# A streamed attention stage whose key band is applied by GpSimd after the exponential

**Trace summary.** How to read it: one execution, slowest core, us unless ns; L and a number is a source line. 1 busy time by engine, 2 the same in 40 slices (tenths; PEclk the granted TensorE clock), 3 DMA queues, 4 the chain that set the end, 5 groups by cost and what they waited for, 6 DMA issues and landing times. The chain is left out here.

```text
span 2497.2 us, 50402 instructions
## 1 busy us (share of the span) xinstructions
PE 2093.1 (84%) x20550; PEld 1659.9 (66%) x20550; DVE 1431.1 (57%) x3461; ACT 817.1 (33%) x1312; POOL 730.0 (29%) x939
## 2 busy tenths in 40 slices
PE   3888888699995999987999979887887877588887
PEld 2566656588884677766888857565665665367666
DVE  3655564455553445546777747457899997333333
ACT  0333333322221333332222212232344443344343
POOL 1434444201111222215565623223444443000000
PEclk7988888899997999997999978795798998699999
DMA  4000000000002000001100010000000000100000
GB/s 133 6 19 19 19 23 23 18 1 1 1 1 72 6 19 36 23 23 68 35 18 35 18 47 1 1 18 5 6 6 23 31 14 18 43 1 26 21 17 21
DMA packets 29994, 56.98 MB, mean 23 GB/s; under 512 B 4800, under 2 KB 10443, under 8 KB 28750
## 3 DMA queue, kind: packets, MB, share of 16 engines
q1 hardware_dynamic: 18638, 39.19, 4.5%
q10 hardware_dynamic: 11136, 14.68, 1.6%
HBM read 22.41 MB, written 2.10 MB: 10 GB/s over the span
## 5 line engine op out<-in xcount | busy, mean ns | idle before, releaser
L1209 DVE TENSOR_REDUCE a_smax<-bank 128x2 f32<-128x320 f32 (+2 forms) x512 | 232.2, 516 | 220.1 <-PE bank L946 220.0
L560 DVE TENSOR_TENSOR m_hid<-m_silu,bank 128x512 f32<-128x512 f32 x256 | 175.6, 687 | 220.3 <-PE bank L393 162.7
L459 ACT ACTIVATE m_silu<-bank 128x512 f32<-128x512 f32 x256 | 153.1, 598 | 444.9 <-PE bank L393 444.9
L402 PEld LDWEIGHTS bank<-wide,m_hid 128*128 128x128 f32 x2048 | 266.2, 191 | 20.9 <-DVE m_hid L560 2.9
L402 PE MATMUL bank<-wide,m_hid 128*128 128x128 f32 x2048 | 271.8, 276 | 2.0 <-DVE m_hid L560 2.0
L1098 ACT ACTIVATE a_prob<-bank 128x768 f32<-128x768 f32 (+1 forms) x256 | 179.8, 754 | 269.1 <-PE bank L981 269.0
L391 PE MATMUL bank<-m_x_hi,m_w_hi 128*128 128x512 f32 x512 | 223.7, 437 | 8.7 <-DVE m_w_lo L551 8.7
L392 PE MATMUL bank<-m_x_lo,m_w_hi 128*128 128x512 f32 x512 | 202.4, 395 | 0.0
L393 PE MATMUL bank<-m_x_hi,m_w_lo 128*128 128x512 f32 x512 | 201.7, 394 | 0.0
L1448 POOL TENSOR_TENSOR a_corner<-a_corner,a_csum 128x1024 f32<-128x1024 f32 x64 | 123.6, 1932 | 249.0 <-DVE a_csum L1861 249.0
L975 PE MATMUL bank<-a_qf,a_kz 32*128 32x160 f32 (+2 forms) x2048 | 134.3, 352 | 33.3 <-DVE a_smax L1209 25.9
(11 more groups left out here) (400 smaller groups left out, 4448.7 us busy)
## 6 DMA issues: line engine op xcount, KB each, us to landing
xg<-x_feat SPq DMA_DIRECT2D x32, 256.0 KB, 2.4
xr<-x_tok SPq DMA_DIRECT2D x32, 256.0 KB, 2.3
wide<-in_m_w SPq DMA_DIRECT2D x6, 1024.0 KB, 6.9
x_tok<-xn ACTq DMA_DIRECT2D x24, 256.0 KB, 2.3
x_feat<-xnf ACTq DMA_DIRECT2D x24, 256.0 KB, 2.4
fold_wst<-in_f_up SPq DMA_DIRECT2D x9, 512.0 KB, 3.9
fold_wst<-in_f_down SPq DMA_DIRECT2D x9, 512.0 KB, 4.8
wide<-in_f_h SPq DMA_DIRECT2D x2, 1024.0 KB, 8.2
```

The lines of the kernel that those rows point to most:

```text
L402: last = pe.matmul(bank[:, DOWN + nth % 2, t * P:(t + 1) * P], hid[:, k % 2, t * P:(t + 1) * P], w2[:, f, :], start=(f % FT == 0 and t == ...
L459: act.activation(silu[:, k % 2, :], bank[:, UP1 + k % 2, :], ACT.Silu).then_inc(silu_done, 1)
L560: dve.tensor_tensor(hid[:, k % 2, :], silu[:, k % 2, :], bank[:, UP3 + k % 2, :], ALU.mult).then_inc(hid_done, 1)
L1209: last = dve.tensor_reduce(smax[:, s, qt, h:h + 5:4], bank[:, b:b + 2, c:c + keys], AX_X, ALU.max)
```

**Starting point.**

| | before |
|---|---|
| median of 3 runs, us | 2494.13 (2493.63 to 2498.78) |
| profiled execution, us | 2498.91 |
| span of the profile, us | 2497.2 |
| PE busy, us (share) | 2093.1 (84%) |
| DVE busy | 1431.1 (57%) |
| ACT busy | 817.1 (33%) |
| POOL busy | 730.0 (29%) |
| mask products L928 of the band stage, first and last start, us | 802.2 to 1116.0 |
| exponentials L1098 of the last stage that uses them, last start, us | 1117.8 |
| granted TensorE clock, mean of the span | 0.902 |

**Computes.**

```python
kp = jnp.pad(k, ((0, 0), (0, 0), (pads, pads), (0, 0)))      # pads = 32, zero keys count
vp = jnp.pad(v, ((0, 0), (0, 0), (pads, pads), (0, 0)))
...
scores = jnp.einsum('bhncd,bhnld->bhncl', qc, kb) / np.sqrt(d).astype(np.float32)
band = (j >= c) & (j < c + WIN)                              # WIN = 64
scores = jnp.where(band, scores, -jnp.inf)
attn = jax.nn.softmax(scores, axis=-1)
o = jnp.einsum('bhncl,bhnld->bhncd', attn, vb).reshape(B, H, S, d)
```

**Change tried.** In the band stage GpSimd multiplies each pair of `prob` by a float32 tile of ones and zeros (`band`, 128x320, read once for each of the two heads) behind the exponential; `weigh` waits for it through `kept`. The key scores start without masks: 512 of the 1024 mask products of the stage go, and 128 GpSimd products of 128x640 come. The query masks and the `rel` stage stay.

```diff
-def bias_mask(pool, sem, count, tile, conditions):
+def bias_mask(pool, sem, count, tile, conditions, inside=0.0, outside=NEG):
...
-        kept = sem("kept") if rel else expd
+        kept = sem("kept")
...
-            masks = sb("masks", [P, 4, 160], BF16)
+            masks = sb("masks", [P, 2, 160], BF16)
             q_regions = [(0, 0, 160, 0, masks[:, 0]), (1, 96, 160, 0, masks[:, 1])]
-            k_regions = [(0, 0, 160, 0, masks[:, 2]), (1, 96, 160, 0, masks[:, 3])]
+            k_regions = [(0, 0, 160, 0, None), (1, 96, 160, 0, None)]
+            band = sb("band", [P, 320])
...
-                    n = bias_mask(pool, pre_mask, n, masks[:, 2], [(32, 1, -1), (31, -1, 1)])
-                    n = bias_mask(pool, pre_mask, n, masks[:, 3], [(64, 1, -1), (-1, -1, 1)])
+                    n = bias_mask(pool, pre_mask, n, band[:, 0:160], [(32, 1, -1), (31, -1, 1)], 1.0, 0.0)
+                    n = bias_mask(pool, pre_mask, n, band[:, 160:320], [(64, 1, -1), (-1, -1, 1)], 1.0, 0.0)
...
                 def keep(n, pair):
                     at = place_of(n, pair)
                     pool.wait_ge(expd, 8 * n + pair + 1)
+                    if not rel:
+                        pool.tensor_tensor(prob[:, at, :, 0:nk], prob[:, at, :, 0:nk], band[:].unsqueeze(1).to_broadcast([P, 2, nk]),
+                                           ALU.mult).then_inc(kept, 1)
+                        return
...
                 for n, step in sections:
-                    if rel and keys_of(n, step):
+                    if keys_of(n, step):
                         seq, quad = keys_of(n, step)
                         keep(seq, 2 * quad)
                         keep(seq, 2 * quad + 1)
```

More of the change, by code:

```diff
@@ L597, in _ @@
                                    base=DH - 1, pattern=[[DH, H]], channel_multiplier=-1)
-def bias_mask(pool, sem, count, tile, conditions):
-    pool.memset(tile, 0.0).then_inc(sem, 1)
+def bias_mask(pool, sem, count, tile, conditions, inside=0.0, outside=NEG):
+    pool.memset(tile, inside).then_inc(sem, 1)
     for base, channel, step in conditions:
@@ L605, in bias_mask @@
         pool.wait_ge(sem, count)
-        pool.affine_select(out=tile, in_=tile, compare_op=ALU.is_ge, fill=NEG, base=base,
+        pool.affine_select(out=tile, in_=tile, compare_op=ALU.is_ge, fill=outside, base=base,
                            pattern=[[step, tile.shape[1]]], channel_multiplier=channel).then_inc(sem, 1)
```

**Effect.**

| | before | after |
|---|---|---|
| median, us | 2496.45 (2493.63 to 2501.89, 4 runs) | 2525.27 (2520.02 to 2532.93, 4 runs) |
| span of the profile, us | 2497.2 | 2518.3 |
| first to last exponential of the band stage, us | 297.5 (820.3 to 1117.8) | 327.8 (811.4 to 1139.2) |
| PE busy | 2093.1 (84%) | 2051.9 (81%) |
| POOL busy | 730.0 (29%) | 921.5 (37%) |

The account below looks back on a forecast made before the run. It took TensorE to bound the band stage (287.7 of 304 us busy), GpSimd nearly as loaded after the change. Masks -30, waits +28, clock +10 made +8 us, rounded to +6: 2500 us, range 2470 to 2525.

Parts of the forecast that it names:

- three outcomes: Whole kernel: faster by over 0.2% (chance 0.35), within 0.2% (0.18), slower by over 0.2% (0.47).
- The length of a product: GpSimd in the band stage: each added 640-element product takes 1.54 us, 197 us for 128 of them.
- The 34 us in a group: GpSimd's work per group of eight quads, from about 260 us in all; as much as TensorE's 8 x 4.3.
- The gain by the removed masks: TensorE, band stage: 512 mask products (53 us) go, 0.3 of 0.83 us per quad fills waits; some 30 us shorter.
- The mechanism: the weighing waits for late products: Band stage: four key spreads, 6.3 us in one go, delay products the weighing needs two steps later; slack 2 to 3 us.
- The size of the wait: Band stage: TensorE waits some 3 to 4 us in each of 8 groups, about 28 us.
- The burst of key spreads: GpSimd, each group: four key spreads take 6.3 us in one go, in front of the products.
- The clock: Band stage: TensorE near 82% busy, granted 0.86 to 0.89; matmul work grows some 30 us, about 10 us counted.
- The sum: Whole change: -30 + 28 + 10 = +8 us, rounded down to a likeliest case of +6 us.
- The faster outcome named in the prediction: Slack swallows most key spreads, clock stays 1.00: about 22 of the 30 us remain, kernel takes 2472 us.

Follow-up runs that it names:

- the kernel without stalls: The changed kernel with the key spread in a two-operation form and GpSimd idle from the norm root until DVE has written the normalised tile: 2484.17 us, ratio 0.9959.

**Why the prediction was wrong.**

The forecast was 2500 us, slower as the likeliest of three outcomes, with 2470 to 2525 us as the range. Measured was 2525.27 us, at the edge and just outside; the loss was 28.8 us where 6 were forecast. The direction came out right, in part by luck: the wait that was forecast is not the one that came. Below, a quad is four heads of a sequence, a step is TensorE's work on one quad, and the weighing is the product of the probabilities with the values.

The main cause of the slowdown: in the second sequence of each group of two GpSimd has 19.9 us of work, with its new products, beside 19.5 us of TensorE's, and it comes late to the norm root (the inverse root of the variance in the LayerNorm), for which DVE waits, so that TensorE stands 5.0 us for the row maxima queued on DVE behind it. The number that shows it: with only the key spreads of GpSimd (its four masked copies of the keys for each group) made shorter (1.57 to 0.77 us each, 3.1 us in a group) and all products in place, the kernel took 2499.3 us instead of 2525.3, and with GpSimd also held off while DVE normalises, 2484.2 us; in the kernel before the short spreads left the stage as it was (297.2 us for 297.5).

Point by point:

- **The length of a product.** Estimated as 1.54 us, measured 1542 ns. Right, and GpSimd's total in the stage was near, about 260 us estimated and 250 measured. The 34 us in a group were worked out wrongly, as 260 us over 8 groups are 32.5; measured were 33.2 in a full group.
- **The gain by the removed masks: the largest mis-sized term.** Forecast were 30 us. With the products cut to 16 elements, the stage was 13.7 us shorter and the kernel 7.3 us by the medians. The error was to count only 0.3 us of the 0.83 us in a quad as filling waits, without a row to say so. The masks of the key scores stood where TensorE waits for the slot (two PSUM banks) that the row maxima free; without them a wait of 0.39 us stands there, and a plain quad went from 4.36 to 4.07 us, so 0.54 us of the 0.83 had filled waits.
- **The mechanism: the weighing waits for late products.** This step failed in the changed kernel. TensorE waited 1.1 us for products up to 1120 us and 45.5 us for DVE's maxima. The chain runs GpSimd, norm root, DVE, maxima, key scores. The prediction followed GpSimd only to the reader of its products, and left out the other thing on its list for which someone waits. With the root moved ahead of the products and GpSimd held off while DVE normalises, the weighing did wait, 2.3 us in a group, and the kernel took 2512.1 us: the forecast wait was there, hidden behind the longer one.
- **The size of the wait.** Forecast 28 us (3 to 4 us in eight groups). Measured 34.5 us: five of 5.0 us, two of 2.2 and 5.2 us at the end. The burst of key spreads was named rightly. What was missing was that DVE's four normalising operations take 3.49 us beside products instead of 1.12.
- **The clock.** Forecast were a busy share of 82% for TensorE and with it a clock of 0.86 to 0.89 for the whole stage, at a cost of about 10 us. The busy share was 78%. The clock was 0.94 in the mean, and 1.00 except in and behind long stalls, where it was 0.50: until 8.5 us behind the first stall of 5.0 us, and until some 4 us behind each of the other four. The step with such a stall took 9.70 us, of which 4.07 are the step without one and 4.98 the wait, so 0.65 us are the clock's; the step behind took 7.29 us in the first case and 5.7 to 6.0 in the others, where the kernel with products of 16 elements took 5.35. Together that is some 7 us for the five. The size came near, the picture was wrong: the clock falls with the stall and comes back behind it, as a stretch of 90 us of the kernel without stalls shows (1.00).
- **The sum.** Set together from the traces: -13.7 + 34.5 + 7 = +28 us, against +30.3 us in the stage. Of the 20 us between this sum and the forecast's +8 (rounded to +6), 16 are the masks' gain and 6.5 the waits, less 3 for the clock.

The faster outcome named in the prediction, 2472 us, in which the slack swallows the key spreads at a clock of 1.00, was reached in kind once GpSimd had room: 2484 us.

What stays open: that no order of the work would have done isn't shown. Another order of DVE's list, with the maxima ahead of the normalising operations, was not run. The part of each of the two causes, late root and slowed DVE, can't be added up. Taken away alone (the root moved ahead of the products, and GpSimd held off while DVE normalises) they gave 8.1 and 4.4 us of the stage, together 11.6, as each time another wait took over; of the orders tried none gave the whole without room on GpSimd. Why the form with two operations is so much shorter on GpSimd wasn't looked into.

**What to carry to other kernels.**

Before an engine off the path is given work, list everything that others wait for on its list, not only the new product's reader, and add up its work over the shortest stretch between two hard deadlines: over a group GpSimd was at 33 us of 44, over the half that counted at 19.9 of 19.5. When reordering takes one wait away and another of like size comes up, take it as a sign that the stretch is full, and try less work in it: here 3.1 us less in a group gave back 21 us. Work removed from TensorE is worth what it delays, not what it lasts: of 0.83 us of masks in a quad, 0.29 us were gained, as the rest stood in front of a slot that wasn't free yet.

**What was not expected of the hardware.**

- GpSimd's multiplication of 128x512 float32 by a column took 1566 ns with one operation and 770 ns with two (the column twice), in the same place of the same stage. The first stage's form, also with two, takes 0.77 us.
- Beside GpSimd's tensor_tensor products DVE's 128x128 tensor_scalar from SBUF took up to 1585 ns, about the length of one product (1542), and 341 ns without them; bn_stats (0.87 us for four) and the maxima from PSUM (1.65 to 1.69 us for four) kept their times, with products and without.
- In stalls of 5.0 us TensorE's clock fell to 0.50 and stayed there for 8.5 us behind the end of the first and some 4 us behind the other four. Of two waits of 2.2 us one (at 862 us) was followed by 3 us at 0.50 and the other (at 1119 us) by none, and waits of 0.4 us in each quad left it at 1.00.
